# A ring of six PSUM banks for scores, maxima and products, two banks for the values, and one reduction per maxima pair

### Which function is being tuned?

```python
x = x + layernorm(attention(layernorm(x)))   # 16 heads of 16, causal softmax, scale 1/4, then Wo and bias
x = x + layernorm(ffn(layernorm(x)))         # silu(x W1^T) * (x W3^T), Walsh-Hadamard over 1024, then W2^T
```

### What was edited?

Scores, maxima, planned uses and the set-up products of W2 now share one ring of six banks, `Rp`. `ring_of_banks` walks through the program order at build time and gives each use the bank, or the adjacent pair of banks, whose latest use is oldest; TensorE waits, ahead of each use, for the readers of the uses that had those banks (`FORMER`). The wait at the head of each body (`first_uses`) is gone. The values have two banks, one per half of the queries. One reduction over `[P, 2, w]` takes both halves of a maxima pair. `down` becomes two uses of one bank each.

```diff
-MB = 3
+RING = 6
-     (8, 0): ("down", 0), (10, 0): ("ln2T", 0), (11, 0): ("v", 0)},
-    {("down", 0): (9, 1), ("v", 0): (11, 1)},
+     (8, 0): ("down", 0), (9, 1): ("down", 1), (10, 0): ("ln2T", 0), (11, 0): ("v", 0)},
+    {("v", 0): (11, 1)},
...
+def ring_of_banks():
+    order = [((kind, j, a), 1) for a in range(4) for kind, j in FRONT_USES] + [(("had", n, 0), 2) for n in range(2)]
+    def body(t, par, second, maxima, front, wo_stage, ffn_stage):
+        uses = uses_of(second, maxima, front, wo_stage, ffn_stage)
+        for s in range(NS):
+            for place in range(2):
+                if second:
+                    order.append((("score", 2 * s + place, t), 2))
+                if maxima:
+                    order.append((("max", 2 * s + place, t + 1), 2))
+                for spot in (0,) if place == 0 else (1, 2):
+                    order.extend(((kind, j, tile_of(kind, j, t)), 1) for (kind, j), at in uses.items() if at == (s, spot))
+    each_body(body)
+    banks, former, last = {}, {}, {b: (-1, None) for b in range(RING)}
+    for n, (use, count) in enumerate(order):
+        chosen = min((range(b, b + count) for b in range(RING + 1 - count)),
+                     key=lambda group: (max(last[b][0] for b in group), sum(last[b][0] for b in group)))
+        banks[use] = list(chosen)
+        former[use] = [u for i, u in enumerate(last[b][1] for b in chosen) if u and u not in [last[b][1] for b in chosen[:i]]]
+        last.update({b: (n, use) for b in chosen})
+    return banks, former
...
-        Sp = ctx.enter_context(nc.psum_tensor("Sp", [P, 2, 512], F32))
-        Vp = ctx.enter_context(nc.psum_tensor("Vp", [P, 512], F32))
-        XMp = ctx.enter_context(nc.psum_tensor("XMp", [P, 2 + MB, 512], F32))
+        Vp = ctx.enter_context(nc.psum_tensor("Vp", [P, 2, 512], F32))
+        Rp = ctx.enter_context(nc.psum_tensor("Rp", [P, RING, 512], F32))
...
+            def wait_for_banks(*use):
+                for before in FORMER[use]:
+                    s, n = read(*before)
+                    pe.wait_ge(s, after(s, n))
...
             def max_piece(t, par, k):
+                wait_for_banks("max", k, t)
                 for half in range(2):
-                    if not (isinstance(t, int) and t == 0 and n < MB):
-                        pe.wait_ge(m_red, after(m_red, 2 * NM * t + n - MB + 1))
...
             def scores(t, par, s, p):
-                pe.wait_ge(exp_done, after(exp_done, 2 * NS * t + 2 * s + p))
+                wait_for_banks("score", 2 * s + p, t)
...
             def pv(t, par, s):
-                    pe.wait_ge(o_copy, after(o_copy, 2 * t + c))
+                    pe.wait_ge(o_copy, after(o_copy, 2 * t + c - 1))
...
             def reduce_piece(t, k):
-                for half in range(2):
-                    n = 2 * k + half
-                    dve.wait_ge(m_full, 2 * NM * t + n + 1)
-                    h = 2 * p + half
-                    dst = m0[:, h, i:i + 1] if r == 0 else m1[:, h, i - 4:i - 3]
-                    nc.vector.tensor_reduce(dst, Mp[:, n % MB, 0:w], AX.X, ALU.max, negate=True).then_inc(m_red, 1)
+                dve.wait_ge(m_full, 2 * NM * t + 2 * k + 2)
+                dst = m0[:, 2 * p:2 * p + 2, i] if r == 0 else m1[:, 2 * p:2 * p + 2, i - 4]
+                nc.vector.tensor_reduce(dst, pair("max", k, t)[:, :, 0:w], AX.X, ALU.max, negate=True).then_inc(m_red, 1)
```

More of the change, by code:

```diff
@@ L84 @@
      (3, 1): ("ffn", 4), (4, 1): ("ffn", 5), (5, 0): ("attn", 0), (5, 2): ("maxT", 0), (6, 0): ("ffn", 6),
-     (7, 0): ("ffn", 7), (8, 0): ("down", 0), (10, 0): ("ln2T", 0)},
-    {("down", 0): (9, 1)}, FULL.places, FULL.lo_before, FULL.lo_after)
+     (7, 0): ("ffn", 7), (8, 0): ("down", 0), (9, 1): ("down", 1), (10, 0): ("ln2T", 0)},
+    {}, FULL.places, FULL.lo_before, FULL.lo_after)
 EARLY = Plan(
@@ L93 @@
     {(0, 0): ("ffn", 0), (0, 1): ("ffn", 1), (1, 0): ("ffn", 2), (1, 1): ("ffn", 3), (2, 0): ("ffn", 4),
-     (2, 1): ("attn", 0), (3, 0): ("ffn", 5), (3, 1): ("ffn", 6), (4, 0): ("ffn", 7), (8, 0): ("down", 0),
+     (2, 1): ("attn", 0), (3, 0): ("ffn", 5), (3, 1): ("ffn", 6), (4, 0): ("ffn", 7), (8, 0): ("down", 0), (8, 1): ("down", 1),
      (10, 0): ("ln2T", 0)},
@@ L113, in uses_of, with tile_of @@
     uses = plan_of(second, maxima, front, wo_stage or ffn_stage).uses
[L114 to L120, removed]
+    return {u: at for at, u in uses.items() if has.get(u, has.get(u[0]))}
+def tile_of(kind, j, t):
+    return {"lnT": t + 5, "qk": t + 5, "v": t + 5, "maxT": t + 1 - j, "attn": t - 4, "ln2T": t - 4, "ffn": t - 5, "down": t - 5}[kind]
 def diagonal(s):
@@ L156, in each_body @@
     body(20, 0, False, False, False, False, True)
+def ring_of_banks():
[19 more added lines that the diff above has]
+    return banks, former
+BANKS, FORMER = ring_of_banks()
 def block(nc, x, wqT, wkT, wvT, woT, bo, w1T, w3T, w2T, had, ident, upper, out):
@@ L237, in w13_part, with bank, bank2, pair @@
             return w13[half][:].rearrange("p m k n -> p (m k n)")[:, bass.ds(1024 * t, 1024)]
-        Sp = ctx.enter_context(nc.psum_tensor("Sp", [P, 2, 512], F32))
-        Vp = ctx.enter_context(nc.psum_tensor("Vp", [P, 512], F32))
-        XMp = ctx.enter_context(nc.psum_tensor("XMp", [P, 2 + MB, 512], F32))
-        Xp, Mp = XMp, XMp[:, 2:2 + MB, :]
-        def X2(bank):
-            return Xp[:, bank, :].rearrange("p (j d) -> p j d", j=2)
+        Vp = ctx.enter_context(nc.psum_tensor("Vp", [P, 2, 512], F32))
+        Rp = ctx.enter_context(nc.psum_tensor("Rp", [P, RING, 512], F32))
+        def bank(*use):
+            return Rp[:, BANKS[use][0], :]
+        def bank2(*use):
+            return bank(*use).rearrange("p (j d) -> p j d", j=2)
+        def pair(*use):
+            b, c = BANKS[use]
+            return Rp[:, b:c + 1, :]
         consts_in = sem("consts_in")
@@ L481, in split_products, with read, x_part @@
                 return mm
[L483 to L493, removed]
+            def read(kind, j, n):
+                return {"lnT": (a_lo, n + 1), "qk": (a_qklo, 2 * n + j + 1), "v": (a_vout, n + 1), "had": (had_out, j + 1),
+                        "maxT": (m_row, 2 * n + j + 1), "attn": (c_raw, n + 1), "ln2T": (c_lo, n + 1),
+                        "ffn": (f_h, 8 * n + j + 1), "down": (f_raw, 2 * n + j + 1),
+                        "score": (exp_done, 2 * NS * n + j + 1), "max": (m_red, NM * n + j + 1)}[kind]
+            def wait_for_banks(*use):
+                for before in FORMER[use]:
+                    s, n = read(*before)
+                    pe.wait_ge(s, after(s, n))
+            def x_part(kind, j, i, n):
+                if i == 0:
+                    wait_for_banks(kind, j, n)
+                half = bank(kind, j, n)[:, i * QT:(i + 1) * QT]
+                a = c = f = n
                 if kind == "lnT":
@@ L515, in x_part @@
                         return
-                    pe.wait_ge(m_cat, 2 * (t - j) + j + 1)
-                    nc.tensor.matmul(Xp[0:32, bank, 0:P], mcat[:, j].rearrange("p h n i -> p (h n i)").bitcast(F32),
+                    pe.wait_ge(m_cat, 2 * n + j + 1)
+                    nc.tensor.matmul(half[0:32, 0:P], mcat[:, j].rearrange("p h n i -> p (h n i)").bitcast(F32),
                                      identF[:], start=True, stop=True).then_inc(m_T, 1)
@@ L541, in x_part @@
                 elif kind == "down":
+                    if i == 1:
+                        return
                     for k in range(NF):
-                        if i == 0:
+                        if j == 0:
                             pe.wait_ge(f_lo, after(f_lo, 8 * f + k + 1))
[L545 to L548, removed]
+                        for m, (lh, rh) in enumerate(((0, 0), (0, 1), (1, 0))):
+                            mm = nc.tensor.matmul(half, hh[lh][:, k, j * P:(j + 1) * P], w2[rh][:, k, :],
+                                                  start=(k == 0 and m == 0), stop=(k == NF - 1 and m == 2))
+                    mm.then_inc(f_down, 1)
+                    return
                 if i == 1:
@@ L555, in max_piece @@
                     pe.wait_ge(stacked[par][part][p], 32 * (t // 2 + 1))
+                wait_for_banks("max", k, t)
                 for half in range(2):
-                    lo, n = 64 * half, 2 * k + half
-                    if not (isinstance(t, int) and t == 0 and n < MB):
-                        pe.wait_ge(m_red, after(m_red, 2 * NM * t + n - MB + 1))
-                    mm = nc.tensor.matmul(Mp[:, n % MB, 0:w], Qs[par][lo:lo + 48, p, i * P:(i + 1) * P],
+                    lo = 64 * half
+                    mm = nc.tensor.matmul(pair("max", k, t)[:, half, 0:w], Qs[par][lo:lo + 48, p, i * P:(i + 1) * P],
                                           Ks[par][lo:lo + 48, p, k0:k0 + w], start=True, stop=not diag)
@@ L563, in max_piece, with mask_piece @@
                         mm.then_inc(m_full, 1)
-            def mask_piece(k):
+            def mask_piece(t, k):
```

(93 more changed lines are left out.)

1 line of the change is left out of this document (removed).

### Where does the old version spend its time?

The page is one execution under the profiler, slowest core; times in us unless marked ns, Lnnn a source line. Parts: engine busy times, 40 slices in busy tenths (PEclk is TensorE's granted clock), DMA queues, the critical chain, the costliest instruction groups (busy, mean ns, idle before and its releaser), DMA issues.

```text
span 1140.9 us, 18845 instructions
## 1 busy us (share of the span) xinstructions
PE 944.9 (83%) x6928; PEld 634.7 (56%) x6928; DVE 681.7 (60%) x1719; ACT 530.2 (46%) x909; POOL 311.0 (27%) x526
## 2 busy tenths in 40 slices
PE   3759888888787979899898989798889898868886
PEld 2635434434345656566666566565555555558876
DVE  6327466566475667667666766576657574235653
ACT  2202455555353645464454545364546454533433
POOL 0052031121212232323223232232323323223433
PEclk9856889889698999999899999898989898988998
DMA  4523512312222222131312222211111111111110
GB/s 126 186 101 116 159 61 93 126 57 99 78 91 81 90 77 102 50 118 58 118 41 75 82 95 82 78 38 67 48 67 49 61 53 49 37 48 39 39 39 19
DMA packets 75597, 88.20 MB, mean 77 GB/s; under 512 B 9073, under 2 KB 57842, under 8 KB 75506
## 3 DMA queue, kind: packets, MB, share of 16 engines
q1 hardware_dynamic: 75506, 87.00, 22.3%
HBM read 48.45 MB, written 38.01 MB: 76 GB/s over the span
## 4 chain that ended last, share of the span: by engine, by line
PE 48%; DMA 16%; ACT 11%; SPq 9%; DVE 9%; issue 5%; POOL 1%; POOLq 0%; ACTq 0%; DVEq 0%
PE XMp L478 16%; PE Sp L581 9%; ACT Pt L746 8%; PE Vp L598 8%; DMA o_scratch<-On 7%; PE XMp L546 6%; PE XMp L560 5%; SPq L340 5%; DVE m L887 2%; DMA r_scratch<-dr 2%; PE XMp L570 2%; SPq L348 2%; DMA oT_hi<-r_scratch 2%; ACT work L737 1%; DVE work L877 1%
## 5 line engine op out<-in xcount | busy, mean ns | idle before, releaser
L887 DVE TENSOR_REDUCE m<-XMp 128x1 f32<-128x512 f32 (+3 forms) x768 | 388.4, 552 | 287.1 <-PE XMp L570 190.3
L746 ACT ACTIVATE Pt<-Sp 128x1024 f32<-128x1024 f32 (+3 forms) x384 | 309.9, 807 | 178.9 <-PE Sp L581 177.7
L581 PE MATMUL Sp<-Qs,Ks 50*128 50x512 f32 (+3 forms) x768 | 178.9, 462 | 72.4 <-ACT Pt L746 68.8
L581 PEld LDWEIGHTS Sp<-Qs,Ks 50*128 50x128 f32 x768 | 75.6, 193 | 233.5 <-ACT Pt L746 166.5
L560 PE MATMUL XMp<-Ks,Qs 48*128 48x512 f32 (+3 forms) x768 | 171.1, 381 | 30.7 <-DVE m L887 16.5
L598 PE MATMUL Vp<-Pt,Vg 128*32 128x512 f32 (+3 forms) x1536 | 178.9, 527 | 1.2 <-POOL Pt L1006 1.2
L478 PE MATMUL XMp<-nT_hi,w_hi 128*128 128x256 f32 x512 | 118.5, 315 | 40.0 <-DVE work L877 33.8
L1003 POOL TENSOR_TENSOR spare_p<-spare_p 1x1 f32<-1x1 f32 x128 | 24.3, 190 | 419.7 <-ACT Pt L746 419.7
L1013 POOL TENSOR_TENSOR hh_lo<-work,hh_hi 128x256 fp32r<-128x256 f32 x128 | 94.7, 740 | 120.1 <-ACT hh_hi L686 120.0
L560 PEld LDWEIGHTS XMp<-Ks,Qs 48*128 48x128 f32 x768 | 94.4, 204 | 49.1 <-DVE m L887 31.0
L478 PEld LDWEIGHTS XMp<-nT_hi,w_hi 128*128 128x128 f32 x512 | 85.4, 208 | 45.8 <-DVE work L877 36.5
(11 more groups left out here) (100 smaller groups left out, 1264.9 us busy)
## 6 DMA issues: line engine op xcount, KB each, us to landing
Qs<-qk_scratch SPq DMA_DIRECT2D x136, 96.0 KB
Ks<-qk_scratch SPq DMA_DIRECT2D x136, 96.0 KB
qk_scratch<-qk_hi SPq DMA_DIRECT2D x16, 512.0 KB, 2.8
qk_scratch<-qk_lo SPq DMA_DIRECT2D x32, 256.0 KB, 3.2
qk_scratch<-qk_hi SPq DMA_DIRECT2D x32, 256.0 KB, 3.2
o_scratch<-On SPq DMA_DIRECT2D x32, 256.0 KB, 4.9
work<-in_x SPq DMA_DIRECT2D x21, 256.0 KB, 3.0
work<-o_scratch SPq DMA_DIRECT2D x32, 128.0 KB
```

The costliest lines, as they stand in the source:

```text
L581: mm = nc.tensor.matmul(Sp[:, half, 0:n], Ks[par][lo:lo + 50, p, kb * P:(kb + 1) * P], Qs[par][lo:lo + 50, p, q0:q0 + n], start=True, stop ...
L746: nc.scalar.activation(Pt[:, s % 2, 2 * p:2 * p + 2, 0:n], Sp[:, :, 0:n], ACT.Exp, scale=SCALE).then_inc(exp_done, 1)
L887: nc.vector.tensor_reduce(dst, Mp[:, n % MB, 0:w], AX.X, ALU.max, negate=True).then_inc(m_red, 1)
```

### What were the times without the change?

| | before |
|---|---|
| time, median of 3 runs (lowest, highest) | 1152.42 us (1145.0, 1163.54) |
| profiled execution: time, span | 1142.66 us, 1140.9 us |
| mean granted TensorE clock | 0.911 |
| PE busy | 944.9 us (83%) |
| DVE busy, instructions | 681.7 us (60%), 1719 |
| ACT busy, instructions | 530.2 us (46%), 909 |
| POOL busy | 311.0 us (27%) |
| `L887` reductions of maxima | x768, 388.4 us |
| `L746` exponentials | x384, 309.9 us |
| chain that ended last, by engine | PE 48%, DMA 16%, ACT 11%, SPq 9%, DVE 9%, issue 5% |

### What did the forecast say?

In bodies with attention, TensorE working in program order was taken to set the pace. 1152 - 34 + 10 = 1128 us; with part swallowed by the denominator chain, about 1131 us, range 1100 to 1168.

### Faster or slower?

The kernel now needs 4.7% more time.

The changed kernel takes 1206.74 us (median of 4 runs, 1199.19 to 1208.66) against 1154.12 us before: ratio 1.0471, interval 1.0386 to 1.0557. It is slower.

What follows compares the result with a forecast made beforehand.

Steps and rivals of the forecast that it cites:

- The saving on exponentials: TensorE's scores waiting for the exponential reading the only score pair: half of 68.8 us counted as saved, 34 us.
- the 10 us given back: On TensorE, maxima now wait for the whole former pair and scores for ffn readers: 10 us added.
- The strongest rival in the forecast: Dense first half: score pairs wait for ffn readers behind VectorE's queue, about 1180 us; slower by over 2%, chance 0.17.
- The denominator chain: Once per body VectorE stands at reciprocals behind SyncE's output store and denominator load; ffn products' 33.8 us wait, nothing counted.
- The reductions: On VectorE, one reduction per maxima pair saves 58 us there; VectorE doesn't set the pace, so 0 counted.
- The second value bank: In PSUM, a second bank for the values removes a wait that hardly shows; no gain in the sum.

### Why was the prediction wrong?

The forecast was 1131 us, faster; the change made the kernel 4.7% slower, 1206.74 us against 1154.12.

**The main cause.** In the changed kernel score products stood behind late VectorE readers: scores waited 51.6 us for ffn readers, and never in the kernel before. The shared ring hands out the bank whose last use was *issued* longest ago, not the one that comes free first. So scores and maxima fall on banks that an ffn product, a projection or a transpose had two places earlier, and the readers of these sit late in VectorE's queue. TensorE works in program order, so one late reader holds up all that follows. The waits for such readers alone, 173 of them, added to the old kernel with its own banks, took it to 1205.87 us, a ratio of 1.0471, as much as the whole change cost. The other way round, counting such banks as two uses younger in the changed kernel, with nothing else altered, gave 1177.08 us, ratio 1.023: half of the loss gone.

**Two parts of the change bring this about: the sharing, and one bank fewer.** Scores, maxima and planned uses had seven banks before and have six now, since the values took one. With seven banks in the ring and one for the values the kernel took 1175.68 us, ratio 1.0149; with six banks owned by kind (one pair for the maxima), 1191.41 us, ratio 1.0299, now with 73.5 us of maxima waiting for reductions. Set beside 1.0471 for six shared banks and 1 for seven owned ones, the missing bank goes with about 3% under either way of dealing the banks out, and the sharing with about 1.6% at either number. This is an estimate from differences of ratios whose intervals are 0.5 to 0.9% to each side. What the missing bank costs by itself in the old layout, with two reductions per pair, wasn't tried.

**The saving on exponentials: right mechanism, its size not separated.** The forecast counted half of the 68.8 us that scores waited for exponentials, 34 us. Measured: 10.5 us are left for scores, and 7.6 are new for maxima on a score's bank, so 50.7 us of waiting went. It brought no time, since scores then waited for other readers: a wait taken away is a gain only if no other wait of that instruction ends later. Part of it may only be hidden behind those: with the recent banks avoided the two waits were 26.9 and 5.8 us, 36.1 less than before the change and close to the forecast.

**The step that failed: the 10 us given back.** The forecast did name scores that wait for ffn readers and maxima that wait for the whole former pair, at 10 us together. The maxima's wait for reductions did not grow (16.5 to 11.7 us); the other part was mis-sized. Scores alone waited 51.6 us for ffn readers, maxima 9.5 us, and both another 23.8 us for readers of projections and transposes, which the forecast didn't have. It had no duration for how late these readers are. The profile before had what was needed: VectorE takes a reduction (685 ns mean at 512 columns, two of them per pair) and at times a tile's statistics before an ffn reader. In the pause at 625 us of the changed kernel the reader ended 4.5 us after its product was begun (622.71 to 627.20). The strongest rival in the forecast was this mechanism: 2 us in two places of 12 bodies, 48 us, and 1180 us in all. Its wait was nearly the 51.6 us measured; it fell short of 1206.74 us by what stood beside it, the other late readers and the slower matmuls of the next paragraph, and its chance of 0.17 was too low.

**The clock was left out.** The forecast summed waits at fixed matmul times. In the two profiles the stretch from body 4 to body 14 grew by 71.3 us: 33.2 us of pauses and 38.1 us more busy time for the same matmuls, at a granted clock of 0.90 and 0.87 in place of 0.94 and 0.93. The Trainium skill (Perfetto Trace Analysis, Matmul Optimizations) says that the matmul engine scales its power with its utilization, so that matmuls should run back to back in batches. The two traces agree as far as they show it: TensorE's busy share of that stretch fell from 87 to 84%, and the granted clock fell with it.

**The denominator chain.** The forecast counted nothing for the once-per-body wait of ffn products behind VectorE's reciprocals. That wait fell from 33.8 to 16.3 us, and the time did not follow. The likely reason, not shown, is that TensorE arrives there later, having waited already.

**The reductions: rightly counted 0, wrongly sized.** The forecast put the saving of VectorE at 58 us, 150 ns for each instruction saved, from mean durations. Measured were 388.4 to 364.7 us, 23.7 us or 62 ns each: the means count what follows one another in part overlapped (243.8 us busy in 384 instructions of 685 ns mean are 635 ns each). Put back to two reductions, the changed kernel took 1206.28 us, so it didn't matter to the time.

**The second value bank.** The forecast counted nothing for it, as it removes a wait that hardly shows. The wait is indeed small, but the forecast put the bank's own price at nothing too. Given back to the ring, the bank was worth about 31 us (1206.74 to 1175.68 us).

### What carries over to other kernels?

A shared ring of buffers should be ordered by when the reader will be done, not by when the writer began: counting slow-read buffers as younger took back half of the loss here. A buffer moved to where it removes no wait is missed where it was. Before sharing buffers between chains, list for each use whose reader it would newly wait for, and where that reader stands in its engine's queue; the waits can be tested alone, by adding them to the kernel before. The Trainium skill (Perfetto Trace Analysis, Optimizing Tensor Performance, Matmuls) advises that independent matmul groups rotate through different PSUM banks so that the evacuation of one overlaps the next; this case bounds it: with seven banks either way, the rotation that all kinds share took 1175.68 us, 1.5% more than the split by kind of before.

### What did the runs show of the hardware?

A pause of TensorE can be followed by a stretch at half the clock. Around the 2.12 us pause before 627.25 us, the changed kernel's windows read (stretch and length in us; busy us and instructions of PE, PEld, DVE, ACT, POOL; granted clock; DMA share and GB/s):

```profile
614.90:621.70 6.80, 6.79 (x40) 4.96 (x41) 3.05 (x5) 3.08 (x5) 2.03 (x3) 0.52 0.23 81
621.70:628.50 6.80, 4.68 (x38) 3.41 (x37) 4.65 (x15) 3.97 (x7) 2.17 (x5) 0.99 0.32 113
628.50:631.90 3.40, 3.40 (x20) 2.36 (x19) 2.07 (x3) 0.70 (x3) 1.47 (x3) 0.53 0.04 6
```

In the 6.8 us with the pause TensorE was busy for 4.68 us at a granted clock of 0.99, nearly all at 2.4 GHz; in the 3.4 us behind it, it was busy throughout at 0.53, nearly all at 1.2 GHz. A pair of ffn matmuls that took 0.40 us at 623.02 took 0.63 us at 629.54. Where this happens, part of the price of a pause is paid after it, in matmuls that themselves wait for nothing, and in a profile it looks like slow matmuls, not like a wait.

Not every pause has this price, and not every slow stretch a pause just ahead: the fully busy stretch from 614.90 to 621.70 us was slow already, and two pauses of 1.19 and 1.23 us before the scores at 591.92 and 597.02 us brought no fall; the clock stayed at 1.00 from 590.6 to 611.0 us. That pauses lower the clock on the whole is supported by the run that only added waits to the kernel before: over bodies 4 to 14 its clock was 0.92 and 0.90 in place of 0.94 and 0.93. That the one brings the other in this stretch is read from the order in the trace; no run set the clock by itself.
